# Projections written out tile by tile, scatter-adds beside eight of them, and small weights fetched inside the norms

## The diff under test

1. `project` has no staging copy: TensorE transposes straight from the source tile. Its loops are written out (25 tiles, no loop instructions), its transposes run two tiles ahead of the products instead of one, and GpSimd does `adds` pairs of scatter-adds beside it (4 pairs in eight of the 19 calls).
2. The pairs are divided anew: 4 fewer in the sums, 8 fewer in the experts of layer 0, 8 fewer in the experts of layer 1, 5 fewer in softmax_numerators, 2 fewer in each of two norms, 1 fewer in a norm and in each of two head_scores; 32 more beside projections.
3. `layer_norm` takes `loads`, which are issued at its start and awaited at its end. Weights and biases that had phases of their own go there, among them 4 MB of expert weights of layer 3. `turn_weights` only transposes.
4. The load of the state is awaited in the first norm, not in its own phase, and the store of the result is split over two queues.

```diff
-    (0, 28), (28, 136), (136, 280), (280, 309), (309, 377), (377, T1))
+    (0, 28), (28, 132), (132, 268), (268, 297), (297, 357), (357, T1))
...
-def layer_norm(k, source, target, gamma=None, beta=None, ahead=None, adds=0):
+def layer_norm(k, source, target, gamma=None, beta=None, ahead=None, adds=0, loads=(), state=False):
...
+                for to, of in loads:
+                    sp.dma_start(to, of).then_inc(others_in, 16)
                 if ahead is not None:
                     ahead(sp)
+                if loads:
+                    sp.wait_ge(others_in, 16 * len(loads))
...
+def fixed_loop(tiles, *parts):
+
+    for t in range(-max(lag for lag, _ in parts), tiles):
+        for lag, do in parts:
+            if 0 <= t + lag < tiles:
+                do((t + lag) // NB, (t + lag) % NB)
...
-def project(k, source, weights, target, bias=None, keep=None, table=None):
+def project(k, source, weights, target, bias=None, keep=None, table=None, adds=0):
...
-                def stage(i, u):
-
-                    pool.wait_ge(turn_ready, freed(i * NB + u, NB))
-                    pool.sem_inc(pace_pool, 1)
-                    pool.tensor_copy(staged[:, u, :], flat(source, i, u)).then_inc(stage_ready, 1)
-                tiles_loop(pool, NT, stage, unroll=NB)
+                add_some(k, pool, adds, out)
...
-                                            staged[:, u, c * kp:(c + 1) * kp], k.ident[:, :])
+                                            flat(source, i, u)[:, c * kp:(c + 1) * kp], k.ident[:, :])
...
-                    tiles_loop(pe, NT, product, (1, turn), unroll=NB)
+                    fixed_loop(NT, (2, turn), (0, product))
...
-                add_some(k, pool, 15, out)
+                add_some(k, pool, 10, out)
...
-        layer_norm(k, k.x[:, :, :], y[:, :, :])
-        layer_norm(k, y[:, :, :], y[:, :, :], ins["L0_ffn_gamma"], ins["L0_ffn_beta"], adds=7)
-        load(k, (wr[:, :, :], ins["L0_ffn_Wr"].rearrange("(c p) e -> p c e", p=P)),
-             (br[:, :], ins["L0_ffn_br"].partition_broadcast(P)), (b2[:, 0, :], ins["L0_ffn_b2"]))
-        project(k, y[:, :, :], wr, logits[:, :, :], bias=br[:, :], keep=(x_high, x_low))
+            layer_norm(k, k.x[:, :, :], y[:, :, :], loads=loads + [
+                (wr[:, :, :], ins["L0_ffn_Wr"].rearrange("(c p) e -> p c e", p=P)),
+                (br[:, :], ins["L0_ffn_br"].partition_broadcast(P)), (b2[:, 0, :], ins["L0_ffn_b2"])])
+        layer_norm(k, y[:, :, :], y[:, :, :], ins["L0_ffn_gamma"], ins["L0_ffn_beta"], adds=5)
+        project(k, y[:, :, :], wr, logits[:, :, :], bias=br[:, :], keep=(x_high, x_low), adds=4)
         top2_gate(k, logits[:, :, :], gate[:, :, :])
-        project(k, gate[:, :, :], b2, y[:, :, :])
+        project(k, gate[:, :, :], b2, y[:, :, :], adds=4)
```

More of the change, by code:

```diff
@@ L181, in load_state, with _ @@
     nc = k.nc
[L182 to L195, removed]
+    with nc.Block() as block:
+        @block.vector
+        def _(dve):
+            dve.memset(k.zero[:, :], 0.0)
+            dve.drain()
+        @block.sync
+        def _(sp):
+            sp.dma_start(k.x[:, 0:NT - 1, :],
+                         k.ins["x"][0:(NT - 1) * P, :].rearrange("(j p) w -> p j w", p=P)).then_inc(k.state_in, 16)
+            sp.dma_start(k.x[0:N - (NT - 1) * P, NT - 1, :], k.ins["x"][(NT - 1) * P:N, :]).then_inc(k.state_in, 16)
 def fill_matrices(k, queue, c):
@@ L843, in layer_norm @@
         out = [sem(f"matrix{m}_out") for m in range(2)]
+        others_in = sem("others_in")
         shared = 0 if gamma is not None else 2
@@ L863, in _ @@
             def _(dve):
+                if state:
+                    dve.wait_ge(k.state_in, 32)
                 with dve.Fori(0, NT // NB) as i:
@@ L907, in _ @@
             def _(act):
+                if state:
+                    act.wait_ge(k.state_in, 32)
                 act.wait_ge(var_ready, 1)
@@ L929, in _, with natural_of, turn_weights @@
                 sp.wait_ge(loaded, 16 * len(pairs))
-def load_transposed(k, *pairs):
+@contextmanager
+def natural_of(k, *weights):
+    with ExitStack() as ctx:
+        tiles, loads = [], []
+        for w in weights:
+            outs, inner = w.shape
+            op = min(P, outs)
+            tile = ctx.enter_context(k.nc.sbuf_tensor(f"natural_{k.nc.next_id()}", [op, outs // op, inner], F32))
+            tiles.append(tile)
+            loads.append((tile[:, :, :], w.rearrange("(a o) i -> o a i", o=op)))
+        yield tiles, loads
+def turn_weights(k, *pairs):
     nc = k.nc
     with k.phase() as (sem, sb, ps):
[L936 to L942, removed]
+        moves = []
+        for target, tile in pairs:
+            op, outs, inner = tile.shape
+            ip = min(P, inner)
+            for o in range(outs):
                 for c in range(inner // ip):
@@ L946, in load_transposed @@
         turned = ps("turned", [P, 4, 512])
-        loaded, turn_ready, moved = sem("loaded"), sem("turn_ready"), sem("moved")
+        turn_ready, moved = sem("turn_ready"), sem("moved")
         with nc.Block() as block:
[L949 to L953, removed]
             @block.tensor
             def _(pe):
-                pe.wait_ge(loaded, 16 * len(natural))
                 for n, (_, source, ip, op) in enumerate(moves):
@@ L985, in project, with _ @@
         p_turned, p_out = bank[:, :, 0:2 * P], bank[:, :, 2 * P:512]
[L986 to L990, removed]
+        turn_ready, turn_copied, out_ready, out_copied, kept = (
+            sem("turn_ready"), sem("turn_copied"), sem("out_ready"), sem("out_copied"), sem("kept"))
+        stored, low_kept = sem("stored"), sem("low_kept")
+        out = [sem(f"matrix{m}_out") for m in range(2)]
         def flat(tensor, i, u):
-            return tensor[:, bass.ds(i * NB + u, 1), :].rearrange("p a b -> p (a b)")
+            return tensor[:, i * NB + u, :]
         with nc.Block() as block:
+            @block.gpsimd
+            def _(pool):
+                add_some(k, pool, adds, out)
             @block.sync
@@ L1935, in layer0_gnn @@
                 rows = ub("rows", [P, NT, D + 2 * H0])
[L1936 to L1940, removed]
+                wT = ub("wT", [P, KC, D])
+                with natural_of(k, ins["L0_gnn_edge_W"], ins["L0_gnn_W"]) as (natural, loads):
+                    layer_norm(k, k.x[:, :, :], xn[:, :, :], state=True, loads=loads + [
+                        (vec[:, 0, :], ins["L0_gnn_a_src"].rearrange("h d -> (h d)").partition_broadcast(P)),
+                        (vec[:, 1, :], ins["L0_gnn_a_dst"].rearrange("h d -> (h d)").partition_broadcast(P)),
+                        (vec[:, 2, :], ins["L0_gnn_bias"].partition_broadcast(P)),
+                        (ew[0:1, :], ins["L0_gnn_edge_b"].rearrange("(a d) -> a d", a=1))])
+                    turn_weights(k, (ewT, natural[0]), (wT, natural[1]))
                 load(k, (ew[1:4, :], ewT[0:3, 0, :]))
@@ L1957, in layer0_gnn @@
                 on_vector(k, work)
[L1958 to L1963, removed]
+                project(k, xn[:, :, :], wT[:, :, :], rows[:, :, 0:D], adds=4)
+                head_scores(k, rows[:, :, 0:D], vec[:, 0, :], rows[:, :, D:D + H0], xn, adds=2)
+                head_scores(k, rows[:, :, 0:D], vec[:, 1, :], rows[:, :, D + H0:D + 2 * H0], xn, adds=2)
                 store(k, (nodes(t["rows0"]), rows[:, :, 0:w]))
@@ L2644, in top2_gate, with expert_biases, gelu_experts @@
         on_vector(k, work)
-def gelu_experts(k, x, gate, out, name, count, pairs):
-    ins, nc = k.ins, k.nc
-    w1, b1, w2 = ins[f"{name}_W1"], ins[f"{name}_b1"], ins[f"{name}_W2"]
-    hc = w1.shape[2] // P
[L2652 to L2659, removed]
-            (lambda e: w2[bass.ds(e, 1), :, :].rearrange("a (c p) d -> p (a c) d", p=P), hc), pairs=pairs)
+def expert_biases(k, ctx, name, count):
+    b1 = k.ins[f"{name}_b1"]
+    hc = b1.shape[1] // P
+    bias = ctx.enter_context(k.nc.sbuf_tensor(f"b1_{name}", [P, count, hc], F32))
+    return [(bias[:, :, c], b1[:, c * P:(c + 1) * P].rearrange("e p -> p e")) for c in range(hc)], bias
+def gelu_experts(k, x, gate, out, name, count, bias, pairs):
+    w1, w2 = k.ins[f"{name}_W1"], k.ins[f"{name}_W2"]
+    hc = w1.shape[2] // P
+    experts(
+        k, x, gate, out, count,
+        [(lambda w, e: [(w[:, :, :], w1[bass.ds(e, 1), :, :].rearrange("a (c p) h -> p (a c) h", p=P))], hc,
+          lambda act, to, source, e, c: act.activation(
+              to, source, ACT.Gelu, bias=bias[:, bass.ds(e, 1), c]), KC)],
+        (lambda e: w2[bass.ds(e, 1), :, :].rearrange("a (c p) d -> p (a c) d", p=P), hc), pairs=pairs)
 def add_to_state(k, *parts):
@@ L2717, in layer1_gnn @@
             rows_low = tb("rows_low", [1, 2 * D])
-            layer_norm(k, k.x[:, :, :], xn[:, :, :])
-            layer_norm(k, xn[:, :, :], xn[:, :, :], ins["L1_gnn_ln_g"], ins["L1_gnn_ln_b"], adds=7)
-            for n, name in enumerate("qkvo"):
-                load_transposed(k, (wT[:, n], ins[f"L1_gnn_W{name}"]))
```

(86 more changed lines are left out.)

80 lines of the change are left out of this document (34 added, 46 removed).

## The program it belongs to

```python
x = x + _L0_gnn_ref(_layernorm(x), L0_gnn_W, ..., edge_attr_3, edge_index)      # attention over the edges
x = x + _L0_ffn_ref(_layernorm(x)[None], gamma, beta, Wr, br, W1, b1, W2, b2)[0]  # 8 experts, top 2
x = x + _L1_gnn_ref(_layernorm(x), edge_index, edge_weight, edge_attr_64, ...)  # q, k, v, o projections
x = x + _L1_ffn_ref(_layernorm(x)[None], ...)[0]                                # 4 experts, routes by attention
x = x + _L2_gnn_ref(_layernorm(x), edge_index, W1, b1, ..., W4, b4)             # four graph convolutions
x = x + _L2_ffn_ref(_layernorm(x)[None], ...)[0]                                # 8 experts
x = x + _L3_gnn_ref(_layernorm(x), W, gamma, beta, edge_weight, src, dst)       # weighted sum over the graph
x = x + _L3_ffn_ref(_layernorm(x)[None], router_w, router_b, W1, b1, W2, b2)[0]   # 32 experts, one per node
```

## The kernel as it stood

| | before |
|---|---|
| median of 3 runs | 8039.82 us |
| the profiled execution's own time | 8035.72 us |
| its span | 8033.7 us |
| PE busy | 5939.1 us (74%) |
| VectorE (DVE) busy | 4357.2 us (54%) |
| ScalarE (ACT) busy | 2327.6 us (29%) |
| GpSimd (POOL) busy | 3737.0 us (47%) |
| mean granted TensorE clock | 0.767 |
| line 2377, scatter-adds inside large phases | 1038.8 us busy, 640 in the first group |
| line 1016, staging copies of GpSimd | 398 ns for 128 x 256, 25 for each projection |
| line 1059, copies of transposed tiles | 475, waiting 365.2 us for PE |

### Its profile

The page is one execution under the profiler, slowest core; times in us unless marked ns, Lnnn a source line. Parts: engine busy times, 40 slices in busy tenths (PEclk is TensorE's granted clock), DMA queues, the critical chain, the costliest instruction groups (busy, mean ns, idle before and its releaser), DMA issues. The chain is left out here.

```text
span 8033.7 us, 152570 instructions
## 1 busy us (share of the span) xinstructions
PE 5939.1 (74%) x33353; PEld 4785.2 (60%) x33354; DVE 4357.2 (54%) x13423; ACT 2327.6 (29%) x7201; POOL 3737.0 (47%) x3630
## 2 busy tenths in 40 slices
PE   4654399956638993899965666649789869989598
PEld 3443266633327992677754444439789849977365
DVE  7776577767764554677775555545210156611422
ACT  0112144421112220488843444412100023301221
POOL 1777366667746784577746777728100000000000
PEclk9665555558858996899975555559889869999599
DMA  7662176646612211466631000121699710052000
GB/s 290 236 229 72 32 190 185 184 88 131 133 24 27 17 1 27 134 192 198 196 74 26 12 12 12 12 35 1 146 227 266 183 17 13 5 146 61 23 0 16
DMA packets 995640, 778.33 MB, mean 97 GB/s; under 512 B 340419, under 2 KB 908280, under 8 KB 988720
## 3 DMA queue, kind: packets, MB, share of 16 engines
q1 hardware_dynamic: 770704, 513.92, 22.7%
q0 software_dynamic: 217088, 226.12, 14.7%
q10 hardware_dynamic: 7568, 34.80, 1.1%
HBM read 546.95 MB, written 229.91 MB: 97 GB/s over the span
## 5 line engine op out<-in xcount | busy, mean ns | idle before, releaser
L2377 POOL DMA_INDIRECT matrix<-cell x640 | 1038.8, 1623 | 295.3 <-issue 167.6
L1546 POOL DMA_INDIRECT s_rows<-rows,rec x464 | 447.3, 964 | 266.5 <-issue 102.0
L2173 POOL DMA_INDIRECT kv_rows<-keyval,rec x464 | 476.8, 1028 | 197.3 <-issue 141.9
L334 POOL DMA_INDIRECT records<-rec,place x416 | 429.5, 1033 | 268.2 <-DVEq L530 137.0
L1030 PE MATMUL bank<-ident,staged 128*128 128x128 f32 (+4 forms) x775 | 212.1, 347 | 421.7 <-POOL staged L1016 421.3
L2579 DVE SCALAR_TENSOR_TENSOR x_state<-p_out,gate_f,x_state 128x256 f32<-128x256 f32 x500 | 240.4, 483 | 505.7 <-PE p_out L2511 496.9
L2509 PE MATMUL p_out<-wo_high,hid_low 128*128 128x256 f32 x1600 | 462.4, 289 | 44.2 <-DVE x_state L2579 24.9
L2510 PE MATMUL p_out<-wo_low,hid_high 128*128 128x256 f32 x1600 | 455.2, 285 | 0.0
L2511 PE MATMUL p_out<-wo_high,hid_high 128*128 128x256 f32 x1600 | 454.9, 284 | 0.0
L2490 PE MATMUL p_hid<-x_low_f,w_high 128*128 128x320 f32 x1280 | 399.4, 312 | 66.5 <-DVE wo_low L2536 63.7
L1863 PE MATMUL p_sum<-msg,hot 128*128 128x264 f32 x928 | 311.1, 462 | 177.9 <-DVE msg L1891 175.6
(11 more groups left out here) (512 smaller groups left out, 18206.5 us busy)
## 6 DMA issues: line engine op xcount, KB each, us to landing
stripe<-matrix SPq DMA_DIRECT2D x125, 1600.0 KB
matrix<-zero SPq DMA_DIRECT2D x50, 1600.0 KB
spilled<-s_rows SPq DMA_DIRECT2D x464, 128.0 KB
h_rows<-spilled SPq DMA_DIRECT2D x464, 128.0 KB
records<-rec ACTq DMA_DIRECT2D x1, 33984.0 KB
rec<-records SPq DMA_DIRECT2D x116, 288.0 KB
feat<-in_edge_attr_dram SPq DMA_DIRECT2D x26, 448.0 KB
matrix<-cell POOLq DMA_INDIRECT x698
```

The lines of the kernel that those rows point to most:

```text
L334: pool.indirect_dma_start(records, bass.IndirectOffsetOnAxis(ap=place[:, h * SR + j:h * SR + j + 1], axis=0), rec[:, h, j, :], None).then_ ...
L1546: pool.indirect_dma_start(s_rows[u][:, :], None, rows, bass.IndirectOffsetOnAxis(ap=field(u, REC_SRC, 1).bitcast(I32), axis=0))\
L2173: pool.indirect_dma_start(kv_rows[:, u % 4, v, :], None, keyvals, bass.IndirectOffsetOnAxis(ap=field(u, v, REC_SRC, 1).bitcast(I32), axis=0))\
L2377: pool.indirect_dma_start(k.matrices[m], bass.IndirectOffsetOnAxis(ap=cell[:, u, where:where + 1], axis=0), cell[:, u, what:what + 1].bitc ...
```

## Timing with the edit

Run time went down by 3.0%.

The kernel after took 7794.31 us (median of four runs, 7785.12 to 7796.52) against 8037.6 us before (now the median of four runs): a ratio of 0.9695, 95% interval 0.9678 to 0.9712, or 243 us less. The profiled execution's span went from 8033.7 to 7783.4 us, 250.3 us less.

The account below looks back on a forecast made before the run. It took the kernel as a chain of phases, each ended by its slowest engine; adds, fetches and projections summed to 223 us saved, with some likely lost to longer adds, giving 7815 us, between 7735 and 7895.

Parts of the forecast that it names:

- the gate projections: Four gate projections: a 1.46 us tile is a round trip between engines; transposes two ahead make it about 1.0, saving 45 us.
- adds: GpSimd's scatter-adds end some phases; fewer pairs save 18 us in softmax, 21 behind layer 0's experts, 10 behind the sums.
- the fetches: Loads of weights, biases and state: about 30 us less in layer 1, 14 in layer 0's experts, 60 elsewhere.
- the other projections: All projections except the four gate ones: about 25 us less together, wide ones being near TensorE's own limit.
- the softmax phase: GpSimd ends at 1779 us, VectorE at 1760; five pairs fewer give back about 18 us.
- the expert phase of layer 0: VectorE idles 28.29 us behind it while GpSimd adds; eight pairs fewer bring back about 21 us.
- the sums: Behind the sums, fewer adds give some 10 us, by estimate.
- 32 pairs hide beside projections: Moved pairs run four at a time, about 15 us, in projections of 25 us or more, and so hide.
- some loss to adds that last longer beside transfers: Some of the 223 us saved is likely lost because adds last longer beside transfers; no separate size given.
- 60 us for the rest: The state's load, other weights, 4 MB of expert weights and two biases: about 60 us less, an estimate.
- The wide projections: Wide projections are near TensorE's own limit; they count within the 25 us for all projections but the gates.
- The written-out code: Fetching 19 projections' written-out code as it runs might cost 0.6 us per tile, 285 us, ending at about 8100 us.

## Looking back

### Why the prediction was right, and where it was wrong

The time lay 21 us below the forecast of 7815 us, inside the range: 243 us less against 223 us forecast. That the sum came so close is in part luck: the gate projections gave about 3 us instead of 45, while adds (34 us), the fetches (about 12 us) and the other projections (13 us) gave more than forecast and made up for it.

**The main cause of the outcome** is that phases no longer wait for work that can be done elsewhere. Two parts of it were undone one at a time: with the scatter-adds put back where they were the kernel took 7877.6 us, 83 us more than the 7794.3 us of the kernel after, and with the fetches put back behind the norms 7888.1 us, 94 us more. The new projections alone, in the kernel before, took 7975.9 us against 8040.0, of which its trace puts 43 us into the projections and the gaps around them. 83 + 94 + 43 = 220 us of the 243. Of the remaining 23 us, 7.8 us lie in the attention of layer 1's expert part, which no edit touches, and about 15 us are by the traces the merging of layer 1's fetch phases into one, which was not run by itself.

**Adds.** The forecast read from VectorE's idle time that GpSimd ends the softmax phase (18 us) and the expert phase of layer 0 (21), and put the sums at 10 us by an estimate. All three held: between the two kernels they gave 19.2, 27.1 and 16.4 us, and with the adds put back they cost 21.3, 29.3 and 10.3 us. It allowed about 7 us between the experts' end and the norm; the gap was 1.19 us once no add was awaited. It missed two other places: `head_scores`, two short VectorE phases of layer 0 with adds beside (7.7 us), and the norms with seven pairs, whose 7.8 us each it counted as fetches. Adds were 83 us by the run, against 49 forecast. The forecast that 32 pairs hide beside projections held: a gate projection took 32.69 us with four pairs and 32.69 us without. It also set aside some loss to adds that last longer beside transfers, and there was none to see: none of the 64 adds beside projections took more than 1.76 us; the long ones, up to 8.9 us, lie beside long work of VectorE, with no more DMA traffic than their own. One such add in a norm of the kernel before with VectorE's work beside it, and the window of this add (the last numbers say granted clock, DMA share 5%, GB/s):

```profile
3116.04 9.98 DVE L902 SCALAR_TENSOR_TENSOR xn_g<-xn_g,var,shift 128x256 f32 x25 [0.35 <-issue]
3119.43 8.01 POOL L820 DMA_INDIRECT matrix<-cells  x1 [0.30 <-issue]
```

```profile
3119.40:3127.40 8.00, 0.00 (x0) 0.00 (x0) 6.62 (x17) 0.00 (x0) 7.97 (x1) 0.50 0.05 0
```

The Trainium skill, in "DMA: Bandwidth & Descriptors", section "SWDGE vs HWDGE vs iDMA", says that for DMAs issued by GpSimd a core of it computes the descriptors in software. The trace agrees in so far as each add holds GpSimd for 1.54 us at least, and it was GpSimd that ended these phases.

**Fetches.** Forecast 30 us in layer 1, 14 us in layer 0's experts and 60 us for the rest; the stretches between the traces shrank by 32, 12 and 87 us, 15.6 us of the first two being adds. Without them the fetches gave about 25 and 4 us there, less than forecast, most clearly ahead of layer 0's experts. The rest was under-priced: the 4 MB of expert weights alone gave 12.9 us, and layer 2's two dozen small vectors 16.7 us.

**Gate projections: the step that failed.** The forecast said that a tile's 1.46 us are "a round trip between engines with one transpose in advance", and that two in advance make it about 1.0 us, 45 us for four. The tile stayed at 1.46 us. VectorE's copies in one gate projection end 1.67 us sooner, but 0.85 us of this only says that its last copy now stands a tile further ahead of the last product; TensorE's work there went from 36.4 to 35.6 us, so the four gave about 3 us in all. The windows of such a projection in the kernel before, and in the kernel after (length, then busy us of PE, PEld, DVE, ACT and POOL, granted clock, DMA share, GB/s), have TensorE busy all the time and the granted clock at 0.50, which is 1.2 GHz:

```profile
2399.00:2432.00 33.00, 33.00 (x69) 13.04 (x68) 6.12 (x22) 8.19 (x22) 3.41 (x18) 0.50 0.00 1
```

```profile
2325.00:2356.00 31.00, 31.00 (x65) 12.17 (x63) 5.84 (x21) 7.82 (x21) 11.48 (x8) 0.50 0.11 1
```

VectorE's wait of 1.18 us for TensorE had been read as latency, and it was TensorE's own work. With the product done twice a tile grew from 1.46 to 2.31 us, by all of the 0.85 us that the product grew. More tiles in advance can't help where TensorE is busy throughout.

**The other projections.** Forecast 25 us, measured 38 us, more than half of it (20 us) in three narrow graph convolutions. With one tile ahead instead of two these took 19.8, 15.7 and 17.2 us instead of 16.6, 10.2 and 15.9. About half of the 20 us is thus the second tile; the other half stayed with one tile ahead and is most likely the written-out loops, which were not run alone. In the second of the three part of the gain is the clock: with two tiles ahead it rose from 1.2 to 2.4 GHz half way, and with one tile ahead it stayed at 1.2 GHz. The Trainium skill, in "TensorE: Matmul & The Clock Gate", section "What's actually happening", has it that "the default state is throttled, and activity releases the throttle". The trace agrees in the narrow projection; in the gate projections 31 us without idle time in the records did not release it. The wide projections were near TensorE's limit, as forecast: once the clock was at 2.4 GHz a tile took 1.08 us before and after.

**The written-out code**, the strongest way to a slower time (8100 us), cost nothing that shows: with the new projections alone in the kernel before, every one of the 19 was shorter, by 0.6 to 8.6 us in VectorE's records. The staging copies of GpSimd, put back into the new project, cost the narrow projections nothing either (17.6, 10.4 and 15.9 us against 17.6, 10.5 and 16.1).

### What to carry to other kernels

Where phases end in barriers, look at each phase for the engine or queue that ends last, and move from it whatever another phase has room for: here the moving of 32 of 416 pairs of adds and of the weights' fetches was worth 83 and 94 of the 243 us, though of the engines only GpSimd does noticeably less, by copies that cost the projections nothing. Before pricing more work in advance, read the busy time and the granted clock of the engine waited for in that stretch: a wait for an engine that is busy throughout is its work, and not a round trip. Where that engine has short gaps, closing them can pay twice, in the gaps and in TensorE's clock, as it did in one narrow projection here.

### What the runs showed of the hardware

- TensorE at 1.2 GHz through work without idle time: 33 us of gate projection (transposes of 128 x 8, products from 8 rows) all busy at a granted clock of 0.50, in the kernel before, in the one after (31 us), and with the product doubled (50 us at 0.50). A narrow projection of 128 x 128 transposes was raised to 2.4 GHz within its 10 us with two tiles in advance; with one tile in advance, and weight loads in 6.8 of 8 us, it was not in 16 us. Gaps between weight loads do not decide it: a logits projection with loads in 27.9 of 28 us stayed at 1.2 GHz, and another narrow one with loads in 4.9 of 6 us was at 2.4 GHz.
- The same wide projection took 27.6 us where the clock was at 2.4 GHz from its start, and up to 30.3 us where it began at 1.2 GHz (mean granted clock 0.90); which of the two it met changed from kernel to kernel, so single microseconds in these projections say nothing about an edit.
- The attention in layer 1's expert part, which no edit touched, took 988.7 us in two kernels (the one before, and the new projections with the staging copies) and 980.4 to 981.7 us in the other six, spread evenly over the whole phase. In both slower kernels GpSimd was busy 749 us in it instead of 741 or 742, with the same 766 instructions. The two are just the ones in which GpSimd makes staging copies elsewhere, so the difference goes with those copies, and why it does stays open; 7.8 of the 250.3 us between the two traces are of this kind.
- A scatter-add of 128 cells holds GpSimd 1.54 us, but single ones in the norms took 8.01 us. They lay beside VectorE's SCALAR_TENSOR_TENSOR work, with the DMA engines busy 5%, and the time was the same in every kernel. What holds them is not shown.
- The gaps behind phases with adds move between kernels whose adds are the same: in the kernel before and in the same kernel with the new projections, 17.35 and 9.4 us behind the sums, and 28.3 and 36.1 us behind layer 0's experts.
